# Last stage: queries rotated behind the row maxima, sines ahead of both normalisings, values ahead of the probabilities

**Profiler page.** How to read it: one execution, slowest core, us unless ns; L and a number is a source line. 1 busy time by engine, 2 the same in 40 slices (tenths; PEclk the granted TensorE clock), 3 DMA queues, 4 the chain that set the end, 5 groups by cost and what they waited for, 6 DMA issues and landing times.

```text
span 1086.7 us, 25261 instructions; the slowest of 8 cores (1070.2 to 1086.7 us)
## 1 busy us (share of the span) xinstructions
PE 922.3 (85%) x10527; PEld 572.6 (53%) x10527; DVE 649.8 (60%) x1285; ACT 613.2 (56%) x1351; POOL 314.1 (29%) x440
## 2 busy tenths in 40 slices
PE   4676999878797588799989999688999989999995
PEld 4454445567655123344534445355767657676664
DVE  1983202895303899520257774667787767877863
ACT  2753322865222854141226666367888868888875
POOL 1012001011101000430101110546667566665641
PEclk9656999755677799899978999989999989999997
DMA  9000000300000000000023210321424233423130
GB/s 281 14 2 1 1 1 0 112 3 4 1 1 0 1 1 0 1 0 1 1 79 94 74 33 10 115 65 40 135 80 135 81 96 79 136 66 90 41 73 9
DMA packets 14978, 53.11 MB, mean 49 GB/s; under 512 B 2256, under 2 KB 5328, under 8 KB 13328
## 3 DMA queue, kind: packets, MB, share of 16 engines
q1 hardware_dynamic: 13769, 47.95, 15.2%
q10 hardware_dynamic: 1095, 3.54, 1.1%
HBM read 31.04 MB, written 1.31 MB: 30 GB/s over the span
## 4 chain that ended last, share of the span: by engine, by line
issue 35%; DVE 18%; ACT 15%; PE 14%; POOL 10%; POOLq 3%; DVEq 2%; DMA 1%; ACTq 1%; PEldq 0%; SPq 0%; PEld 0%
DVE arena L1298 6%; POOL arena L2327 3%; ACT arena L2087 2%; DVE arena L2194 2%; PE ps L1855 2%; ACT arena L2096 2%; ACT L2126 2%; ACT L2113 2%; PE ps L1835 2%; POOL arena L2314 1%; ACT pack_tern L2080 1%; ACT arena L2065 1%; POOL arena L798 1%; ACT pack_tern L2113 1%; DVE arena L2199 1%
## 5 line engine op out<-in xcount | busy, mean ns | idle before, releaser
L1835 PE MATMUL ps<-arena,pack_tern 128*128 128x512 f32 x228 | 112.1, 629 | 8.7 <-ACT arena L2050 8.7
L887 PE MATMUL ps<-arena,pack_tern 128*128 128x512 f32 x256 | 110.4, 593 | 3.1 <-DVE arena L930 3.1
L265 POOL TENSOR_SCALAR rstd<-mv 128x2 f32<-128x2 f32 (+1 forms) x23 | 5.3, 231 | 346.3 <-DVE mv L232 345.8
L1595 DVE TENSOR_REDUCE arena<-ps 106x1 f32<-106x512 f32 x128 | 83.8, 687 | 30.5 <-PE ps L1401 27.9
L1183 PE MATMUL ps<-arena,pack_const 128*128 128x512 f32 x128 | 65.3, 634 | 21.1 <-DVE arena L1298 20.9
L2327 POOL TENSOR_TENSOR arena<-arena 128x1024 f32<-128x1024 f32 (+1 forms) x38 | 77.6, 2041 | 18.3 <-DVE arena L2199 18.1
L887 PEld LDWEIGHTS ps<-arena,pack_tern 128*128 128x128 f32 x256 | 48.5, 190 | 65.1 <-issue 60.3
L2087 ACT ACTIVATE arena<-ps,arena 128x64 f32<-128x64 f32 x304 | 66.0, 330 | 24.2 <-DVE arena L2217 24.2
L2337 POOL TENSOR_TENSOR arena<-arena 128x512 f32<-128x512 f32 (+1 forms) x57 | 75.2, 1333 | 5.5 <-issue 0.2
L1557 ACT ACTIVATE arena<-ps 128x848 f32<-128x848 f32 x64 | 56.2, 878 | 34.6 <-PE ps L1425 33.9
L330 DVE TENSOR_TENSOR arena<-ps,arena 128x512 f32<-128x512 f32 x4 | 2.8, 692 | 118.8 <-PE ps L895 118.8
(11 more groups left out here) (298 smaller groups left out, 2018.8 us busy)
## 6 DMA issues: line engine op xcount, KB each, us to landing
arena<-arena SPq DMA_DIRECT2D x57, 256.0 KB, 3.8
arena<-in_deep SPq DMA_DIRECT2D x5, 1600.0 KB, 9.7
pack_tern<-in_tern SPq DMA_DIRECT2D x2, 2888.0 KB, 14.3
arena<-in_deep SPq DMA_DIRECT2D x5, 1049.5 KB, 6.0
arena<-arena SPq DMA_DIRECT2D x32, 128.0 KB, 2.8
arena<-scr_k SPq DMA_DIRECT2D x16, 144.0 KB
arena<-in_deep ACTq DMA_DIRECT2D x3, 662.5 KB, 3.9
arena<-in_mod SPq DMA_DIRECT2D x4, 384.0 KB, 7.7
```

The costliest lines, as they stand in the source:

```text
L887: last = T.matmul(m.ps[:, n % 8, :], w[:, k, j * P:(j + 1) * P], src[:, k, cols], start=k == 0, stop=k == HB - 1)
L1595: V.tensor_reduce(f.mp[n % 2][:, j:j + 1], m.ps[0:QW, job_at(n, j) % 2, :], AX, ALU.max).then_inc(s["s_read"], 1)
L1835: last = T.matmul(m.ps[:, at + half, :], f.xa[:, f.at(t)], w.wqkv[:, j * INNER + half * BLK:j * INNER + (half + 1) * BLK], start=True, sto ...
```

**Old kernel.**

- Median of three runs: 1092.93 us (1088.18, 1092.93, 1145.0)
- Profiled execution, its own time: 1088.53 us
- Span of its slowest core (6): 1086.7 us
- Spans of the 8 cores: 1070.2 to 1086.7 us
- Busy, share of span: PE 85%, DVE 60%, ACT 56%, POOL 29%
- Chain that ended last: issue 35%, DVE 18%, ACT 15%, PE 14%, POOL 10%
- L2327 (add_sines) in that chain: 3% of the span
- L2087 (exponentials), L2096 (turned_back) in that chain: 2% each

**Computes.**

```python
for i in range(DEPTH):                       # 6
    x = attn_layer(shift_tokens(x), Wqkv[i], q_scale[i], k_scale[i], Wo[i]) + x
    x = ffn_layer(shift_tokens(x), ln_g[i], ln_b[i], W1[i], b1[i], W2[i], b2[i]) + x

def attn_layer(x, Wqkv, qs, ksc, Wo):
    q, k, v = (sh(t) for t in jnp.split(x @ Wqkv, 3, -1))
    q = l2norm(q) * qs
    k = l2norm(k) * ksc
    q = q * cos * scale + rotate_half(q) * sin * scale
    k = k * cos * inv + rotate_half(k) * sin * inv
    out = local_attention(q, k, v)           # windows of 32 queries, 64 keys, softmax
    return out @ Wo
```

**Change tried.** Three engines get another order of the same instructions; none is added or left out. On TensorE the turning of the first half of the probabilities moves behind the ungated half of the feed-forward projection and the values' projection. On VectorE the rotation of the next visit's queries moves ahead of the first sums and reciprocals. On GpSimd the sines of the next queries are added ahead of both normalisings, not between them.

```diff
@@ deep_tensor
         if ffn:
             gates(i - 1)
-        if here:
-
-            pe.wait_ge(s["exped"], 4 * i + 4)
-            probs(i, 0)
         if ffn:
             ungated(i - 1)
         if after:
             values(i + 1)
         if here:
+
+            pe.wait_ge(s["exped"], 4 * i + 4)
+            probs(i, 0)
             probs(i, 1)
@@ deep_vector
             maxima(i, 0)
             maxima(i, 2)
-            reciprocals(i, 0)
         if after:
             rotate(i + 1, 0, Q_AT)
         if here:
+            reciprocals(i, 0)
             reciprocals(i, 1)
@@ deep_gpsimd
             normed_tokens(i - 1)
-        if here:
-            normalise(i, 0)
         if after:
             add_sines(i + 1, 0)
         if here:
+            normalise(i, 0)
             normalise(i, 1)
```

**After the run.** Run time went up by 4.2%.

| | before | changed |
|---|---|---|
| Median | 1095.11 us (4 runs) | 1136.95 us (4 runs) |
| Ratio | | 1.0425, 95% interval 1.0373 to 1.0477: slower |
| Profiled execution, its own time | 1088.53 us | 1137.86 us |
| Spans of the 8 cores | 1070.2 to 1086.7 us | 1115.3 to 1136.0 us |

The medians hold one run each in which a whole die ran at a lower clock; the ratio leaves those out. It amounts to some 46 us on 1090.

The account below looks back on a forecast made before the run. No engine is full; a chain through VectorE, GpSimd, TensorE and ScalarE bounds each visit. ScalarE's 1.8 us per visit, with the scaling as much or a little more, gives 32 to 38 us over 18 visits: 1126 us, range 1109 to 1138.

Parts of the forecast that it names:

- the term of 1.8 us per visit: On ScalarE, the second half's copies of turned probabilities begin at about 935.5, not 933.67: 1.8 us per visit on the chain.
- as much or a little more: The queries' scaling, which waits for the norms, was to move by 1.8 us per visit or a little more.
- The rotation starts 0.4 us earlier and no more: On VectorE, the next queries' rotation waits for their projection, so it starts at about 926.7 instead of 927.08: 0.4 us gained.
- Both normalisings behind the sines make the second end 0.7 us later: On GpSimd, sines end at about 931.5, normalisings of about 1.01 us each follow; the second ends near 933.6, 0.7 us later.
- ScalarE: first half from 933.3, second from 935.5: First half's copies begin at about 933.3 and take 1.53 us, norms take 0.6 us, second half begins at about 935.5.
- The count: The loss per visit, over the 18 visits that have a next one, gives 32 to 38 us.
- The way out that was named: If ScalarE's copies fill waits elsewhere, only GpSimd's 0.7 us stays, 13 us in all: 1106 us; within 2% had chance 0.13.

**Why the prediction held in its mechanism and fell short in size.**

The forecast was slower, 1126 us in a range of 1109 to 1138, from 32 to 38 us of loss. It was slower by 4.25% (3.7 to 4.8%), 46 us on 1090: the direction and the mechanism were right, the loss too small by a quarter.

**Main cause.** ScalarE copies the turned probabilities in two halves and works in program order: first half, norms, second half. The first half is now turned 3.7 us later in each visit that has a next one (10.25 us after the scores' start instead of 6.58) and its copies start 3.0 us later (10.91 instead of 7.89), so that ScalarE's gap, in which they used to run, stays empty (2.88 us idle). The copies, 1.55 us, then stand in front of the norms and of the second half's copies, which start at 13.13 instead of 11.13 us. From there to its copy of the turned queries, 6.1 us later, ScalarE has no pause in either kernel, and the next scores come 7.66 us behind the start of the second half's copies before and 7.89 us in the changed kernel, so that a visit of the usual length takes 21.02 us instead of 18.79. Emptying that gap alone, by moving the norms ahead of the copies in the kernel before, cost 1.30%, 1.01 us a visit, and the second half's copies came 1.00 us later. With the norms ahead of the copies in the changed kernel the loss fell from 4.25% to 2.61%; a visit lost 1.57 us, and the second half's copies came 1.57 us later. The Trainium skill says in "PSUM — Partial Sum Buffer", section "Engine vs sequencer instructions", that the queues of ScalarE, VectorE and GpSimd are strict FIFO. The trace agrees: the norms' input was there at 965.41, and they started at 967.32.

**The step that failed: the term of 1.8 us per visit.** The sum was 18 visits times 1.8 us, by which ScalarE's second half comes later, with "as much or a little more" for the queries' scaling, which waits for the norms. A visit lost 2.23 us. Of these, 2.00 us are ScalarE's second half, 0.2 us more than the term. The other 0.2 us are the path over the scaling, for which the sum had no term of its own. The scaling moved by 2.96 us (11.19 to 14.15), by a full microsecond more than ScalarE's second half. The norms in front of it moved by 2.44 us, since all of the late first half lay before them, and the clamp between norms and scaling, on GpSimd, took 0.81 us instead of 0.29, as it now falls beside VectorE's addition of two operands in SBUF (L2203, 968.01 to 968.70); where the norms came early again it took 0.28. Most of the 2.96 us didn't count: TensorE turns the scaled queries (L1956), and there some 0.6 us had been slack, so that this turning came 2.39 us later (16.20 instead of 13.81 us after the scores' start). Some 0.2 us more came back behind it. The changed kernel's own visits show the size: in the eleven of core 0 that ran at a granted clock of 1.00 with a clamp of 0.80 to 0.82 us, the next scores came 7.87 to 7.89 us behind the start of the second half's copies, and in the two with a clamp of 0.53 and 0.57 us they came 7.66 us behind it, as before.

**The rotation starts 0.4 us earlier and no more.** This held in the main. It started 4.25 us after the scores instead of 4.54, 0.3 us earlier, as the queries' projection ends it. VectorE's part was not run by itself. It can hardly gain more than this, since the reciprocals that it steps over took only 0.9 us and most of that lay beside the projection.

**Both normalisings behind the sines make the second end 0.7 us later.** This held: 11.10 instead of 10.38 us after the scores' start.

**ScalarE: first half from 933.3, second from 935.5.** From the scores' start these are 10.8 and 13.0 us; they came at 10.91 and 13.13. These small delays are the 0.2 us by which 1.8 was short of 2.00.

**The count.** 18 visits times 2.23 us is 40 us, itself above the 38 us that the forecast allowed. From the first scores to the last, core 0 of the changed kernel needed 386.1 us against 341.2, 44.9 us more. The other 4.8 us lie in single visits. The first lost 4.5 us, with a mean granted clock of 0.79 for 0.92 before, and the second only 1.2 us. Two later ones lost 3.3 and 3.5 us, at 0.92 and 0.93, and one lost 3.3 us at 1.00, with 0.76 us in which TensorE paused inside the scores and the profile names no releaser. The time that counts is that of the slowest core, and there the clock weighs more. A window of it (core 3), and one of core 0 (us, busy of PE, PEld, DVE, ACT and POOL, PEclk, DMA share, GB/s):

```profile
730.00:845.00 115.00, 102.00 (x1329) 75.25 (x1330) 71.37 (x143) 79.33 (x199) 58.51 (x58) 0.78 0.26 70
...
724.00:829.00 105.00, 85.78 (x1329) 61.05 (x1330) 71.03 (x143) 77.80 (x198) 59.76 (x57) 1.00 0.28 75
```

Core 3 did in 115 us at 0.78 the five visits that core 0 did in 105 us at 1.00. The slowest core before (6) had two such visits, of 23.77 and 21.76 us, at 0.86 and 0.92. Whether the change makes the clock fall more often is open; no run shows it.

**Which part did it.** TensorE's order alone costs 3.88%, GpSimd's alone 7.26%, and all three parts together 4.25%: they don't add, because both hold back the same first half, whose turning starts 9.9, 10.5 and 10.25 us after the scores' start in the three kernels, for 6.6 before. With GpSimd's order TensorE, which turns the first half ahead of the values' projection, waits for it for 3.7 to 4.0 us; behind this wait the projection runs mostly at a lower clock. TensorE's order puts the projection into that wait (6.75% is lost with GpSimd's and VectorE's parts without it).

**The way out that was named**, that ScalarE's copies fill waits elsewhere and the time is 1106 us, did not come: a ScalarE that only lost its gap, with all else in place, made each visit 1.01 us longer.

**What to carry to other kernels.**

Before work is moved later on one engine, look in the trace for the gap of the next engine that this work used to fill, and for what stands behind it in that engine's program order. The price is what that work pushes once it is late (here 1.0 to 2.2 us a visit for copies of 1.55 us), not the delay of the moved instruction (3.7 us). Follow every consumer behind that slot, not only the one on the chain of before: here the queries' scaling, which had 0.6 us to spare, moved by 3.0 us and added 0.2 us. A chain of waits shows only the path that ended last: ScalarE's share of it fell from 15% to 6%, though 2.00 of the 2.23 us lost are ScalarE's. The check for this is an interval that stays the same from kernel to kernel, such as the 6.1 us from the second half's copies to the queries' copy. When an order is changed on one engine, the same item should be followed through all the others, since a pair of reorderings can cost less than the dearer one alone.

**What the runs showed of the hardware.**

GpSimd's clamp of 128x32 took 0.28 us by itself and had a median of 0.81 us over the 19 visits of one core once it fell beside VectorE's addition of two SBUF operands; that addition in turn took 0.69 us when it ran first and 1.03 us when GpSimd's scaling was already running. Clamp and addition on core 0, in the kernel before and in the changed one (duration ns min/median/max):

```profile
L2331 POOL TENSOR_SCALAR arena<-arena x19: 284/285/297, 697.2 to 1038.1; 128x32 f32<-128x32 f32 x19
...
L2204 DVE TENSOR_TENSOR arena<-arena x19: 1025/1031/1511, 698.6 to 1039.6; 128x512 f32<-128x512 f32 x19
```

```profile
L2330 POOL TENSOR_SCALAR arena<-arena x19: 284/807/819, 693.8 to 1079.7; 128x32 f32<-128x32 f32 x19
...
L2203 DVE TENSOR_TENSOR arena<-arena x19: 691/693/1506, 695.2 to 1079.4; 128x512 f32<-128x512 f32 x19
```

The Trainium skill has this in "SBUF — State Buffer", section "Summary: rules for kernel authors": of a VectorE operation with two SBUF inputs and a GpSimd operation that reads SBUF, the later one waits until the first is through. The trace agrees in kind: the clamp starts 0.02 us behind the addition and ends at 968.84, 0.14 us after it, and in the kernel before the addition starts at 935.15, 0.49 us ahead of the scaling's end, and ends 0.54 us after it. Both times the later one ends 0.14 to 0.15 us earlier than the wait plus its own time would give (an estimate from 0.28 and 0.69 us).

Where TensorE had to wait for the first half ahead of the values' projection, it idled for 3.7 to 4.0 us, and its next four projection matmuls took for instance 3.24 us (GpSimd's and VectorE's parts without TensorE's) and 3.43 us (GpSimd's part alone) instead of 1.99. In the first of these kernels the granted clock was 1.00 in the stretch with the idling and a mean of 0.72 in the stretch behind it. In two visits of the same core the clock stayed at 1.00 behind the same idling, and the four took 1.88 us.
